# Reloading attention weights one iteration later, and value weights ahead of query and key weights

## The chip, the cores and the metric

The kernel runs on one core of one Trainium2 chip. The metric is the device time of one execution in microseconds (us); the number quoted is a median over runs. The core has five engines that run their own instruction streams and meet at semaphores: TensorE (PE, matrix products), VectorE (DVE), ScalarE (ACT), GpSimd (POOL) and SyncE (SP). DMA transfers are issued from the queues of SP, ACT and POOL and are carried out by 16 DMA engines that all queues share.

## The reference

Four blocks follow each other. The change touches the first alone, an attention block over 8 batches with 16 heads of 64:

```python
h = einsum('od,bdl->bol', Wqkv_i, z1ss[:, :, s:e]) + einsum('od,bdl->bol', Winj_i, u1ss[:, :, s:e])   # i = 0, 1: halves of the columns
q, k, v = split(concatenate(chunks), 3)
score = einsum('bndi,bndj->bnij', q + r_w_bias, k) / 8
prob  = softmax(score)
attn_vec = einsum('bnij,bndj->bndi', prob, v)
x = einsum('od,bdl->bol', Wo, attn_vec) + bo + z1ss
out = (x - mean) * rsqrt(var + eps)
```

Here z1ss is `x` and u1ss is `ctx_2048`, both (8, 256, 512). After it come a recurrent token-mixing block (L1), a decoder layer with two attentions and an MLP (L2), and a non-local block of 1x1 convolutions (L3). All of them are left as they are.

## The kernel before, in words

**Tiling.** `l0_attention` works on pairs of heads (8 pairs, `HP`) and two batches at a time (`LANES` = 2, `TURNS` = 4). One iteration `n` of its loops, from 0 to 63, is one head pair of one batch: `where(n)` gives the turn (n // 16), the pair and the lane. So two neighbouring iterations, an even one and the odd one behind it, share the weights of one head pair.

**Weights.** Each product is made of three terms, from operands that were split into a high and a low part (`w_hi`, `w_lo`). The query and key weights of one head pair are a hi and a lo tile of 1 MB each, in two buffers, `i = pair % 2`. The value weights `wv_hi`, `wv_lo` are of the same size, serve two head pairs (four iterations), and have a single buffer. In the first turn the weights are loaded raw, split on ACT and DVE and stored to scratch memory (`kept_w_hi` and so on). In the three later turns the split weights are loaded back from there, 24 head pairs of `w` and 12 of `wv`, by DMAs that ACT issues: that is `load_w` (L686 to L689) and `load_wv` (L691 to L694), called at L722 to L727.

**Order on TensorE.** In iteration n: `scores(n, (0, 1))` (L453), then the projections of queries and keys of iteration n + 1 (`project`, L419), `scores(n, (2, 3))`, `turn_sums(n - 1)` (L462), `project_out(n - 2)` (L492), `weigh_values(n - 1)` (L478), and, if the pair of n + 1 is even, `project_v(n + 1)` (L437). `project` waits at its first product until both parts of its weights are in: a wait for `w_in[i]` at 32 more than for the load before, 16 for each part. `project_v` waits likewise for `wv_in`. Everything behind such a wait on TensorE waits with it.

**Order on ScalarE.** In iteration n: exponentials of the first half (L576), `queries(n + 1)` (L599), `outputs`, `keys(n + 1)` (L583), `sums(n - 1)`, exponentials of the second half, then the weight loads of this iteration, then `weighed(n - 1)` (L612) and `values(n + 1)` (L592). With t counting head pairs over all turns, `load_w(t, part)` is called at n = 2(t - 2) with the hi part and at n = 2(t - 2) + 1 with the lo part. The tile is needed by `project(2t)`, in TensorE's iteration 2t - 1 = n + 3 as counted from the hi part. `load_wv` brings the hi part at n = 1, 5, 9, ... and the lo part at n = 2, 6, 10, ... (modulo 4: 1 and 2), behind `load_w`.

**Transposed probabilities.** The exponentials are transposed in blocks on DVE (L783) and moved to their place by 64 KB DMAs (`l_probT<-l_prob`, L281), 9 of 16 from SP and 7 from POOL for each half of an iteration. `weigh_values` waits for them.

Of the kernel before, what the change touches and what calls it, by code (L numbers as in the profile page):

```python
# [6 lines left out]
F32 = mybir.dt.float32  # L7
# [11 lines left out]
LANES = 2  # L19
TURNS = B // LANES  # L20
# [3 lines left out]
class Slot:  # L24
# [6 lines left out]
    full = property(lambda s: s.bank["full"])  # L31
# [123 lines left out]
def l0_attention(nc, kept, first, d, x, u, att, x1):  # L155

    D, HP = 64, 8
# [7 lines left out]
    QUADS = HP // 2  # L165
# [7 lines left out]
    def where(n):  # L173

        t, l = n // LANES, n % LANES
        return t // HP, t % HP, l
# [19 lines left out]
    def scratch(name, shape):  # L196
        return nc.dram_tensor(name, shape, F32, kind="Internal").ap()

    w_scratch = [scratch(f"kept_w_{part}", (HP, P, KT, 2, 2, P)) for part in ("hi", "lo")]
    wv_scratch = [scratch(f"kept_wv_{part}", (QUADS, P, KT, 2, 2, P)) for part in ("hi", "lo")]  # L200

    with Phase(nc, "l0") as ph:
        S = ph.slots(plan)
# [4 lines left out]
        wv_hi, wv_lo = [ph.sb(f"wv_{part}", [P, KT, 2, 2, P], F32R) for part in ("hi", "lo")]  # L208
# [23 lines left out]
        w_stored, wv_stored = [ph.sem(f"w_stored{i}") for i in range(2)], ph.sem("wv_stored")  # L232
        w_in, wv_in = [ph.sem(f"w_in{i}") for i in range(2)], ph.sem("wv_in")
# [23 lines left out]
        def full(eng, s):  # L257

            eng.wait_ge(s.full, s.k + 1)
# [24 lines left out]
        def projected(eng, n):  # L284

            full(eng, S[f"v{n}_1"] if where(n)[1] % 2 == 0 else S[f"k{n}"])

        with ph.block() as block:
# [278 lines left out]
            def _(act):  # L567
                def exponentials(n, its):
                    i = 2 * n + its[0] // 2
                    if i >= RING:  # L570
                        half_moved(act, i - RING)
                    for it in its:
                        for h in H2:
                            s = S[f"s{n}_{it}{h}"]
                            act.wait_ge(max_ready, 2 * IT * n + 2 * it + h + 1)
                            act.activation(prob[i % RING][:, :, it % 2, h, :].rearrange("p (q t) s -> p t q s", q=Q),  # L576
                                           s.ap[:, :].rearrange("p (t q s) -> p t q s", t=IT, q=Q), ACT.Exp, bias=nmax[:, n % 2, it, h:h + 1],
                                           accum_out=rsum[:, n % 2, it, h:h + 1]).then_inc(s.drained, 1)

                def keys(n):  # L580
                    s, l = S[f"k{n}"], where(n)[2]
                    full(act, s)
                    act.activation(k_hi[l][:, :], s.ap[:, :], ACT.Copy, scale=SCALE).then_inc(k_hi_ready, 1)  # L583
# [11 lines left out]
                def queries(n):  # L595
                    bp, pair, l = where(n)
                    s = S[f"q{n}"]
                    full(act, s)
                    act.activation(q_hi[l][:, :], s.ap[:, :], ACT.Identity, bias=rb[:, pair:pair + 1]).then_inc(q_hi_ready, 1)  # L599

                def sums(n):
                    s = S[f"r{n}"]
                    full(act, s)
                    act.wait_ge(scaled, n)
                    act.activation(rT[:, :], s.ap[:, :], ACT.Copy).then_inc(s.drained, 1)

                def weighed(n):
                    s = S[f"o{n}"]
                    full(act, s)
                    if n:  # L610
                        act.wait_ge(oT_ready, n)
                    act.activation(oT[:, :], s.ap[:, :], ACT.Copy).then_inc(s.drained, 1)  # L612

                def outputs(n):
                    act.wait_ge(scaled, n + 1)
                    if n:
                        full(act, S[f"w{n - 1}_{RT - 1}"])
                    act.activation(oT_hi[:, :], oT[:, :], ACT.Copy).then_inc(oT_hi_ready, 1)

                def split_x(bp, l):  # L620
                    act.wait_ge(xraw_in, 32 * (bp * LANES + l))
                    if bp:
                        projected(act, LANES * (HP * bp - 1) + l)
                    act.activation(x_hi[l][:, :, :], xraw[:, :, :], ACT.Copy).then_inc(x_hi_ready, 1)

                def split_w(p):
                    act.wait_ge(wraw_in, 16 * p)
                    if p >= 2:
                        projected(act, LANES * (p - 2) + 1)
                        act.wait_ge(w_stored[p % 2], 32 * (p // 2))  # L630
                    act.activation(w_hi[p % 2][:, :, :, :, :], wraw[:, :, :, :, :], ACT.Copy).then_inc(w_hi_ready, 1)

                def split_wv(g):
                    act.wait_ge(wvraw_in, 16 * (g + 1))
                    if g:
                        projected(act, LANES * 2 * (g - 1) + 1)
                        act.wait_ge(wv_stored, 32 * g)
                    act.activation(wv_hi[:, :, :, :, :], wvraw if g else wvraw0, ACT.Copy).then_inc(wv_hi_ready, 1)

                def split_wo():  # L640
                    act.wait_ge(wo_in, 16)
                    act.activation(wo_hi[:, :, :], wo_raw, ACT.Copy).then_inc(wo_hi_ready, 1)

                def bias_rows():
                    s = S["cb"]
                    full(act, s)
                    act.activation(cb[:, :], s.ap[:, 0:RT], ACT.Copy).then_inc(cb_ready, 1)
                    act.wait_ge(cb_ready, 1)
                    act.sem_inc(s.drained, 1)

                def centred():
                    for r in range(RT):
                        full(act, S[f"nc_{r}"])
                    for r in range(RT):
                        s = S[f"nc_{r}"]
                        ins = act.activation(xf[:, r, :], s.ap[:, :], ACT.Square, bias=cb[:, r:r + 1])
                        if r == RT - 1:
                            ins.then_inc(nsq_ready, 1)
                        act.activation(an[:, r, :], s.ap[:, :], ACT.Identity, bias=cb[:, r:r + 1]).then_inc(s.drained, 1)
# [24 lines left out]

                def load_w(t, part):
                    p, i = t % HP, t % 2  # L686
                    full(act, S[f"k{LANES * (t - 2) + 1}"])
                    act.wait_ge(w_stored[i], 32 * QUADS)
                    act.dma_start((w_hi, w_lo)[part][i][:, :, :, :, :].bitcast(F32), w_scratch[part][p]).then_inc(w_in[i], 16)  # L689

                def load_wv(g, part):  # L691
                    projected(act, LANES * 2 * (g - 1) + 1)
                    act.wait_ge(wv_stored, 32 * QUADS)
                    act.dma_start((wv_hi, wv_lo)[part][:, :, :, :, :].bitcast(F32), wv_scratch[part][g % QUADS]).then_inc(wv_in, 16)  # L694

                for h in H2:
                    own = slice(h * RT, (h + 1) * RT)
# [12 lines left out]
                for n in range(HALF):  # L710
                    bp, pair, l = where(n)
                    exponentials(n, (0, 1))
                    if n + 1 < HALF:
                        queries(n + 1)
                    if n > 1:
                        outputs(n - 2)
                    if n + 1 < HALF:
                        keys(n + 1)
                    if n:
                        sums(n - 1)  # L720
                    exponentials(n, (2, 3))
                    t = n // LANES + 2  # L722
                    if HP <= t < TURNS * HP:
                        load_w(t, l)
                    t -= 1 - l
                    if HP <= t < TURNS * HP and t % 2 == 0:
                        load_wv(t // 2, 1 - l)  # L727
                    if n == 0:
                        split_wo()
                    if bp == 0 and l == 0 and pair + 1 < HP:  # L730
                        split_w(pair + 1)
                    if bp == 0 and l == 1 and pair % 2 == 0 and pair + 2 < HP:
                        split_wv(pair // 2 + 1)
                    if pair == HP - 1 and bp + 1 < TURNS:
                        split_x(bp + 1, l)
                    if n == BIAS:
                        bias_rows()
                    if n == CENTRE:
                        centred()
                    if n:  # L740
                        weighed(n - 1)
                    if n + 1 < HALF:
                        values(n + 1)
                    if n == SUMMED:
                        moments()
                    if n == NORMED:
                        normed()
# [2488 lines left out]
```

## Time and profile before

| | |
|---|---|
| median of 3 runs | 3390.04 us (3387.74 to 3392.14) |
| profiled execution, its own time | 3387.74 us |
| its span | 3385.9 us |
| granted TensorE clock, mean | 0.955 |
| busy share of the span | PE 92%, DVE 70%, ACT 51%, POOL 21% |
| DMA | 434.80 MB, mean 128 GB/s |

The span is the time from the first to the last instruction in the trace; the execution's own time is 1.8 us longer. L0 takes the stretch up to about 1250 us, and the weight reloads lie between 283 and 1163 us. In the rows, "PE" is a matrix product and "PEld" a weight load of the array. "ACTq" and "SPq" are DMA issues in the queues of ACT and SP. A bracket at the end of a row says how long the engine was idle before it and what ended the idle time. PEclk is the granted TensorE clock as a share of 2.4 GHz: 1.0 is that level, 0.5 is the level of 1.2 GHz, and what lies between is a mean over the stretch.

### The profile page before, as it was taken

The numbers are of one execution on the slowest core, as the hardware profiler recorded it, in microseconds if no ns is written. First come the engines' busy times: TensorE is split into PE (matmuls) and PEld (weight loads), VectorE is DVE, ScalarE is ACT, GpSimd is POOL, SyncE is SP. The second block draws the span as 40 slices with busy tenths as digits, with TensorE's granted clock in tenths as the row PEclk, the third lists the DMA queues.
The fourth block names the chain that finished last, engine by engine and source line by source line (L and its number), as shares of the span: only waits on it lengthen the run. The fifth ranks groups of instructions, "written<-read, shape, count | busy, mean of one in ns | idle before, by whom it ended". The sixth has DMA issues, their size and how long they took to land. (4 is left out here: it accounts for less than half of the span.)

```text
span 3385.9 us, 55605 instructions
## 1 busy us (share of the span) xinstructions
PE 3102.2 (92%) x20384; PEld 2385.0 (70%) x20384; DVE 2360.7 (70%) x3589; ACT 1741.1 (51%) x4185; POOL 703.0 (21%) x1207
## 2 busy tenths in 40 slices
PE   7899999999999977899999996589999999699998
PEld 6777788778877855566666653478888787588875
DVE  6776776777666755999999998267777888443212
ACT  4445555545544534455555643357777777432222
POOL 2444444454444430000000000011111111000000
PEclk9999999999999988899999997789999999899999
DMA  7668866777775655444455543300011111310004
GB/s 249 212 212 270 253 195 204 222 231 220 210 215 173 197 157 160 113 110 111 113 121 113 118 104 78 118 1 26 26 57 51 43 42 34 116 50 11 15 14 168
DMA packets 179678, 434.80 MB, mean 128 GB/s; under 512 B 52912, under 2 KB 61104, under 8 KB 154960
## 3 DMA queue, kind: packets, MB, share of 16 engines
q1 hardware_dynamic: 120256, 262.17, 27.1%
q10 hardware_dynamic: 28304, 106.09, 8.8%
q0 software_dynamic: 30848, 62.97, 7.4%
q8 instruction: 165, 2.70, 0.3%
q14 instruction: 105, 0.86, 0.1%
HBM read 233.95 MB, written 62.91 MB: 88 GB/s over the span
## 5 line engine op out<-in xcount | busy, mean ns | idle before, releaser
L281 POOL DMA_DIRECT2D l_probT<-l_prob x896 | 441.2, 500 | 252.5 <-DVE l_prob L783 232.8
L761 DVE TENSOR_REDUCE l_nmax<-l_bank 128x1 f32<-128x512 f32 x512 | 316.9, 681 | 199.2 <-PE l_bank L453 199.2
L576 ACT ACTIVATE l_prob<-l_bank,l_nmax 128x512 f32<-128x512 f32 x512 | 344.5, 688 | 151.5 <-DVE l_nmax L761 130.9
L783 DVE STREAM_TRANSPOSE l_prob<-l_prob 128x1024 f32<-128x1024 f32 x256 | 314.4, 1228 | 20.7 <-DVE l_acc L804 9.3
L419 PE MATMUL l_bank<-l_x_hi,l_w_hi 128*128 128x256 f32 x1024 | 297.5, 291 | 24.4 <-DVE l_x_lo L852 11.4
L419 PE MATMUL l_bank<-l_x_hi,l_w_lo 128*128 128x256 f32 x1024 | 290.7, 284 | 0.0
L419 PE MATMUL l_bank<-l_x_lo,l_w_hi 128*128 128x256 f32 x1024 | 290.5, 284 | 0.0
L1822 DVE TENSOR_TENSOR_SCAN l_kv<-l_wx,l_kv 128x2056 f32<-128x2056 f32 x64 | 283.9, 4436 | 3.1 <-DVE l_sxc L1943 1.5
L478 PE MATMUL l_bank<-l_probT,l_v 128*64 128x256 f32 x2048 | 248.8, 397 | 36.2 <-issue 17.1
L2396 ACT ACTIVATE l2a_sc<-l2a_sc,l2a_nmax 128x256 f32<-128x256 f32 x512 | 254.8, 508 | 41.1 <-DVE l2a_nmax L2512 41.1
L478 PEld LDWEIGHTS l_bank<-l_probT,l_v 128*64 128x64 f32 x2048 | 148.1, 142 | 131.5 <-issue 48.0
L419 PEld LDWEIGHTS l_bank<-l_x_hi,l_w_hi 128*128 128x128 f32 x1024 | 197.0, 192 | 47.9 <-issue 38.6
L2512 DVE CUSTOM_DVE_ANT_0 l2a_sc<-l2a_sc,l2a_mb 128x256 f32<-128x256 f32 x512 | 217.0, 484 | 0.0
L419 PEld LDWEIGHTS l_bank<-l_x_hi,l_w_lo 128*128 128x128 f32 x1024 | 197.3, 193 | 0.0
L419 PEld LDWEIGHTS l_bank<-l_x_lo,l_w_hi 128*128 128x128 f32 x1024 | 197.3, 193 | 0.0
L2505 DVE SCALAR_TENSOR_TENSOR l2a_sc<-l2a_bank,l2a_m 128x512 f32<-128x512 f32 x256 | 158.7, 681 | 52.8 <-PE l2a_bank L2268 52.8
L380 POOL TENSOR_TENSOR l_oT<-l_oT,l_rT 128x512 f32<-128x512 f32 x64 | 101.5, 1586 | 402.5 <-ACT l_oT L612 402.5
L2876 DVE TENSOR_TENSOR l2b_h_lo<-l2b_hf,l2b_h_hi 128x512 fp32r<-128x512 f32 x64 | 44.0, 691 | 199.1 <-ACT l2b_h_hi L2819 199.1
L2812 ACT ACTIVATE l2b_hf<-l2b_bank,l2b_b 128x512 f32<-128x512 f32 x64 | 44.0, 688 | 255.2 <-PE l2b_bank L2754 255.2
L1814 DVE TENSOR_TENSOR l_kv<-l_vb,l_ik 128x2048 f32<-128x2048 f32 x64 | 145.9, 2279 | 7.2 <-DMA l_vb<-vd 6.7
L437 PE MATMUL l_bank<-l_wv_hi,l_x_hi 128*128 128x256 f32 x512 | 148.3, 290 | 1.9 <-DVE l_wv_lo L820 1.9
L2279 PE MATMUL l2a_bank<-l2a_ident,l2a_sc 128*128 128x128 f32 x1024 | 133.2, 277 | 16.7 <-DVE l2a_oT L2525 8.7
(348 smaller groups left out, 7998.8 us busy)
## 6 DMA issues: line engine op xcount, KB each, us to landing
l_probT<-l_prob SPq DMA_DIRECT2D x1152, 64.0 KB, 2.8
l_vb<-vd SPq DMA_DIRECT2D x64, 1024.0 KB
l_probT<-l_prob POOLq DMA_DIRECT2D x896, 64.0 KB, 2.4
l_w_hi<-kept_w_hi ACTq DMA_DIRECT2D x24, 1024.0 KB, 5.6
l_w_lo<-kept_w_lo ACTq DMA_DIRECT2D x24, 1024.0 KB, 5.9
l_wv_hi<-kept_wv_hi ACTq DMA_DIRECT2D x12, 1024.0 KB, 8.5
l_wv_lo<-kept_wv_lo ACTq DMA_DIRECT2D x12, 1024.0 KB, 9.3
kept_w_hi<-l_w_hi SPq DMA_DIRECT2D x8, 1024.0 KB, 10.0
```

The source lines that it names most:

```text
L281: eng.dma_start(probT[i % RING][r * SQ:(r + 1) * SQ, g, :, :, :, :], prob[i % RING][g * SQ:(g + 1) * SQ, r * IT:(r + 1) * IT, :, :, :]).th ...
L419: mm = pe.matmul(s.ap[:, c * ROWS:(c + 1) * ROWS], a[:, kt, c, g, :], b[:, kt, c * ROWS:(c + 1) * ROWS], start=m == 0, stop=m == 3 * KT - 1)
L437: mm = pe.matmul(s.ap[:, at], a[:, kt, jt * P:(jt + 1) * P], b[:, kt, c, :, :], start=m == 0, stop=m == 3 * KT - 1)
L478: mm = pe.matmul(s.ap[own, f * ROWS:(f + 1) * ROWS], v[l][:, pair % 2, j, own], half[:, :, :, j, h, :], start=j == 0, stop=j == IT - 1)
L576: act.activation(prob[i % RING][:, :, it % 2, h, :].rearrange("p (q t) s -> p t q s", q=Q), s.ap[:, :].rearrange("p (t q s) -> p t q s", t ...
L761: dve.tensor_reduce(nmax[:, n % 2, it, h:h + 1], s.ap[:, :], AX.X, ALU.max, negate=True).then_inc(max_ready, 1)
L783: dve.transpose(own, own).then_inc(turned, 1)
L1814: dve.tensor_tensor(kv[n % NK][:, :, 1:ROWS + 1], vb[n % NV][:, :, :], ik[:, ct, :].unsqueeze(1).to_broadcast([P, NJ, ROWS]), ALU.mult).th ...
L1822: dve.tensor_tensor_scan(own, wx[:, :, :].rearrange("p j t -> p (j t)"), own, 0.0, ALU.mult, ALU.add)\
L2396: ins = act.activation(to[:, r, :], to[:, r, :], ACT.Exp, scale=-1.0, bias=nmax[:, k % SC_RING, i, r:r + 1], accum_out=rsum[:, k % SC_RING ...
L2505: dve.scalar_tensor_tensor(out=sc[k % SC_RING][i][:, :, :], in0=s.ap[:, :].rearrange("p (r j) -> p r j", r=RT), scalar=HD ** -0.5, in1=own ...
L2512: dve.tensor_tensor_reduce(out=to[:, r, :], in0=to[:, r, :], in1=own[:, r, :], scale=-1.0, scalar=3.0e38, op0=ALU.add, op1=ALU.min, accum_ ...
```

## The change

Both loads are now issued by one function. The call in iteration n takes t from n - 1 instead of n, so the hi part of `w` goes out in the odd iteration and the lo part in the even iteration after it, each one iteration later than before. Where t is even, the part of `wv` is issued first and the part of `w` behind it in the same iteration. The wait ahead of a load is now the one that `load_wv` had (`projected`), at the last product that read the old weights of that pair of iterations. The number of DMAs and of bytes is the same.

```diff
                 def load_w(t, part):
                     p, i = t % HP, t % 2
-                    full(act, S[f"k{LANES * (t - 2) + 1}"])
+                    projected(act, LANES * (t - 2) + 1)
+                    if i == 0:
+                        act.wait_ge(wv_stored, 32 * QUADS)
+                        act.dma_start((wv_hi, wv_lo)[part][:, :, :, :, :].bitcast(F32), wv_scratch[part][p // 2]).then_inc(wv_in, 16)
                     act.wait_ge(w_stored[i], 32 * QUADS)
                     act.dma_start((w_hi, w_lo)[part][i][:, :, :, :, :].bitcast(F32), w_scratch[part][p]).then_inc(w_in[i], 16)
-
-                def load_wv(g, part):
-                    projected(act, LANES * 2 * (g - 1) + 1)
-                    act.wait_ge(wv_stored, 32 * QUADS)
-                    act.dma_start((wv_hi, wv_lo)[part][:, :, :, :, :].bitcast(F32), wv_scratch[part][g % QUADS]).then_inc(wv_in, 16)
...
-                    t = n // LANES + 2
+                    t = (n - 1) // LANES + 2
                     if HP <= t < TURNS * HP:
-                        load_w(t, l)
-                    t -= 1 - l
-                    if HP <= t < TURNS * HP and t % 2 == 0:
-                        load_wv(t // 2, 1 - l)
+                        load_w(t, 1 - l)
```

Only ScalarE's stream changes; TensorE's has the same products and waits in the same order. The first piece is ScalarE's iteration 12, where the reloads begin. `l0_w_hi0` is the hi tile of query and key weights in buffer 0.

```order
 L576 ACTIVATE l0_prob1,l0_rsum<-l0_bank2,l0_nmax 128x4x4x32
 L576 ACTIVATE l0_prob1,l0_rsum<-l0_bank3,l0_nmax 128x4x4x32
-L689 DMA l0_w_hi0<-kept_w_hi 128x2048
 L631 ACTIVATE l0_w_hi1<-first_anx 128x2048
 L612 ACTIVATE l0_oT<-l0_bank7 128x512
```

Iteration 12 issued the first reload; now it issues none.

The second piece is ScalarE's iterations 13 and 14, the pattern of all iterations that are 1 and 2 modulo 4.

```order
-L689 DMA l0_w_lo0<-kept_w_lo 128x2048
-L694 DMA l0_wv_hi<-kept_wv_hi 128x2048
+L690 DMA l0_wv_hi<-kept_wv_hi 128x2048
+L692 DMA l0_w_hi0<-kept_w_hi 128x2048
 L612 ACTIVATE l0_oT<-l0_bank7 128x512
...
 L576 ACTIVATE l0_prob2,l0_rsum<-l0_bank2,l0_nmax 128x4x4x32
 L576 ACTIVATE l0_prob2,l0_rsum<-l0_bank3,l0_nmax 128x4x4x32
-L689 DMA l0_w_hi1<-kept_w_hi 128x2048
-L694 DMA l0_wv_lo<-kept_wv_lo 128x2048
+L690 DMA l0_wv_lo<-kept_wv_lo 128x2048
+L692 DMA l0_w_lo0<-kept_w_lo 128x2048
```

The lo tile of buffer 0 moved from the first place of iteration 13 to the second place of iteration 14, behind the lo tile of the value weights.

The third piece is ScalarE's iterations 15 and 16, the pattern of all iterations that are 3 and 0 modulo 4.

```order
 L576 ACTIVATE l0_prob1,l0_rsum<-l0_bank2,l0_nmax 128x4x4x32
 L576 ACTIVATE l0_prob1,l0_rsum<-l0_bank3,l0_nmax 128x4x4x32
-L689 DMA l0_w_lo1<-kept_w_lo 128x2048
+L692 DMA l0_w_hi1<-kept_w_hi 128x2048
 L624 ACTIVATE l0_x_hi1<-l0_xraw 128x2048
...
-L689 DMA l0_w_hi0<-kept_w_hi 128x2048
+L692 DMA l0_w_lo1<-kept_w_lo 128x2048
```

These iterations still issue one load each; it is now that of buffer 1.

## Rows read from the trace of the kernel before

**Rows 1.** The page: busy time and share by engine; PEclk in 40 slices of the span.
```profile
PE 3102.2 (92%) x20384; PEld 2385.0 (70%) x20384; DVE 2360.7 (70%) x3589; ACT 1741.1 (51%) x4185; POOL 703.0 (21%) x1207
...
PEclk9999999999999988899999997789999999899999
```

**Rows 2.** Stage view, 300 to 1220 us: busy us of each engine, PEclk, DMA share, GB/s.
```profile
300.00:1220.00 920.00, 891.10 (x6874) 725.38 (x6872) 658.22 (x906) 467.70 (x1122) 440.53 (x793) 0.99 0.71 211
```

**Rows 3.** Timeline of ScalarE, iteration 38: start us, duration, what.
```profile
763.61 0.33 ACTq L689 DMA_DIRECT2D l_w_hi<-kept_w_hi  x1
...
764.03 0.47 ACTq L694 DMA_DIRECT2D l_wv_lo<-kept_wv_lo  x1
```

**Rows 4.** Timeline of TensorE, the start of iteration 39.
```profile
766.87 0.51 PE L453 MATMUL l_bank<-l_k_hi,l_q_hi 64*128 64x512 f32 x2
...
768.48 0.39 PE L419 MATMUL l_bank<-l_x_hi,l_w_hi 128*128 128x256 f32 x1
```

**Rows 5.** Tile view of kept_wv_lo, 320 to 1225 us: loads, their time to landing.
```profile
L694 ACTq DMA_DIRECT2D l_wv_lo<-kept_wv_lo x12: 389/446/990, 326.3 to 1148.4; - x12
...
DMA to landing us min/median/max: 8.3/9.3/11.4
```

**Rows 6.** Tile view of kept_w_hi, 305 to 1225 us, the same.
```profile
L689 ACTq DMA_DIRECT2D l_w_hi<-kept_w_hi x23: 326/327/345, 325.9 to 1148.0; - x23
...
DMA to landing us min/median/max: 5.0/5.7/7.4
```

**Rows 7.** Timelines of ScalarE and TensorE: iterations 14, 50 and 54, their last loads and next projections.
```profile
326.29 0.44 ACTq L694 DMA_DIRECT2D l_wv_lo<-kept_wv_lo  x1
331.71 0.36 PE L419 MATMUL l_bank<-l_x_hi,l_w_hi 128*128 128x256 f32 x1 [0.93 <-issue]
979.57 0.39 ACTq L694 DMA_DIRECT2D l_wv_lo<-kept_wv_lo  x1
987.03 0.39 PE L419 MATMUL l_bank<-l_x_hi,l_w_hi 128*128 128x256 f32 x1
1069.60 0.39 ACTq L694 DMA_DIRECT2D l_wv_lo<-kept_wv_lo  x1
1082.03 0.39 PE L419 MATMUL l_bank<-l_x_hi,l_w_hi 128*128 128x256 f32 x1
```

**Rows 8.** The same, iteration 40: a lone load and the next projection.
```profile
798.99 0.33 ACTq L689 DMA_DIRECT2D l_w_hi<-kept_w_hi  x1
809.79 0.38 PE L419 MATMUL l_bank<-l_x_hi,l_w_hi 128*128 128x256 f32 x1
```

**Rows 9.** Timeline of TensorE: waits of weigh_values for moved probabilities.
```profile
283.57 3.26 PE L478 MATMUL l_bank<-l_probT,l_v 128*64 128x256 f32 x16 [2.26 <-issue]
290.26 2.27 PE L478 MATMUL l_bank<-l_probT,l_v 128*64 128x256 f32 x12 [3.43 <-DMA l_probT<-l_prob]
414.94 1.95 PE L478 MATMUL l_bank<-l_probT,l_v 128*64 128x256 f32 x16 [2.20 <-issue]
419.11 1.08 PE L478 MATMUL l_bank<-l_probT,l_v 128*64 128x256 f32 x8 [2.22 <-DMA l_probT<-l_prob]
704.39 1.95 PE L478 MATMUL l_bank<-l_probT,l_v 128*64 128x256 f32 x16 [2.23 <-issue]
708.97 1.30 PE L478 MATMUL l_bank<-l_probT,l_v 128*64 128x256 f32 x10 [2.63 <-DMA l_probT<-l_prob]
```

**Rows 10.** Timeline of TensorE: two longer waits.
```profile
204.50 1.12 PE L478 MATMUL l_bank<-l_probT,l_v 128*64 128x256 f32 x4 [5.28 <-issue]
1003.21 0.50 PE L492 MATMUL l_bank<-l_oT_hi,l_wo_hi 128*128 128x512 f32 x1 [3.82 <-ACT first_anx L659]
```

**Rows 11.** Stage view: the 8 us behind idle gaps of 5.28, 3.82 and 2.22 us.
```profile
204.50:212.50 8.00, 8.00 (x50) 5.80 (x51) 3.45 (x4) 5.11 (x10) 1.43 (x1) 0.72 0.32 75
1003.21:1011.21 8.00, 7.80 (x48) 5.04 (x49) 3.13 (x4) 1.70 (x3) 0.82 (x1) 0.79 0.18 50
419.11:427.11 8.00, 8.00 (x66) 7.05 (x68) 0.00 (x0) 1.27 (x3) 5.25 (x9) 1.00 0.66 177
```

## The prediction

> **What bounds the kernel now.** I read the page first. TensorE is busy for 92% of the span, the next engine, VectorE, for 70% [rows 1]. The chain of waits at the end lies in the last block, far from the change, so I asked the stage view for the stretch of the reloads. From 300 to 1220 us TensorE works 891.1 of 920 us, at a granted clock of 0.99, and the DMA engines are 71% busy [rows 2]. So TensorE is the bound there, with 28.9 us of idle time in the whole stretch, and a stall put into its stream moves everything behind it. No wait of TensorE in this stretch is ended by a weight reload. The question is only how early each reload lands, and how much of that lead the change spends.
>
> For that I read the timelines of ScalarE and TensorE side by side at one ordinary iteration that is 2 modulo 4, number 38. ScalarE issues the reload in first place at 763.61 and the one in second place at 764.03 [rows 3]. TensorE begins iteration 39 with its scores at 766.87 and the projection at 768.48 [rows 4]. From the second issue to the projection it is 768.48 - 764.03 = 4.45 us. The tile view says what a reload in second place needs: 8.3 to 11.4 us, median 9.3, over twelve of them [rows 5]. One in first place or alone needs 5.0 to 7.4, median 5.7 [rows 6]. Before, the tile in second place is the lo part of the value weights, wanted only in `project_v` at the end of iteration 39, behind the projection, the second scores and the weighing, so the 4.45 us hurt nobody.
>
> **The change part by part.** No DMA is added or dropped but for the two ends (below), and the number of bytes in each iteration is the same. What changes is which tile lies in which place.
>
> *Iterations 2 modulo 4* (14, 18, ... 58: twelve). The second place now holds the lo part of the query and key weights of buffer 0. `project` of iteration n + 2 wants it, and that is TensorE's next projection, the one 4.45 us away. TensorE must wait for it, since both parts count towards one wait. Behind it in its queue stand the projection, the second scores, the weighing, everything. I assume that the landing time belongs to the place and not to the tile: same size, same queue, same moves of probabilities beside it. The stall is landing minus lead:
> - seven iterations (18, 22, 26, 34, 38, 42, 58) have the lead of 4.45: 9.3 - 4.45 = 4.85 us each, 33.95;
> - three (14, 30, 46) have 331.71 - 326.29 = 5.42, since TensorE is held there a little by another operand [rows 7]: 3.88 each, 11.64;
> - iteration 50 has 987.03 - 979.57 = 7.46 [rows 7]: 1.84;
> - iteration 54 has 1082.03 - 1069.60 = 12.43 [rows 7]: none.
> Together 47.4 us. With the shortest landing in all (8.3) it is 7 x 3.85 + 3 x 2.88 + 0.84 = 36.4, with the longest (11.4) 7 x 6.95 + 3 x 5.98 + 3.94 = 70.5.
>
> *Iterations 0 modulo 4.* The lo part of buffer 1 goes out alone, one iteration before its use. Here `project_v` stands between, and the lead is 809.79 - 798.99 = 10.8 us [rows 8] against at most 7.4 for a lone load [rows 6]: hidden, with 3.4 us to spare. *Iterations 1 and 3 modulo 4* now issue hi parts, wanted an iteration later still: hidden. The value weights move to first place and land sooner, which nobody waits for: nothing gained.
>
> *The clock.* A stall of TensorE costs more than itself. After it has stood idle for 5.28 us or 3.82 us [rows 10], the granted clock over the next 8 us is 0.72 and 0.79, that is partly at the level of 1.2 GHz; after two idle gaps of about 2.2 us close together it stays at 1.00 [rows 9, 11]. All of that stretch is bound by the products, so the work lost is 8 x (1 - 0.72) = 2.2 us and 8 x (1 - 0.79) = 1.7 us. I give 2.2 to each of the seven stalls of 4.85, 1.7 to each of the three of 3.88, and nothing to the short one: 15.4 + 5.1 = 20.5. Bounds: nothing at all, and 2.2 for all eleven, 24.6.
>
> *Given back.* In two places TensorE waits soon after such a stall for probabilities that are still being moved: 2.20 + 2.22 us at 415 to 419, behind iteration 18, and 2.23 + 2.63 at 704 to 709, behind iteration 34 [rows 9]. Those moves are issued by SP and POOL after transposes that TensorE's stall does not hold up, so they end at the same moment, and TensorE, arriving 4.85 us later, finds them done. Minus 9.3. Bounds: 0 and 9.3.
>
> *The two ends.* Iteration 12 no longer issues 1 MB. There TensorE waits 3.43 us for moved probabilities at 290.26 [rows 9], with that load in flight beside the moves. The wait may shrink by anything between nothing and all of it, with the 1.7 us of clock behind it: 0 to 5.1. I take 2, since stores of split weights are in flight there too. Iteration 60 gets one lone load more, with the lead of 10.8: nothing.
>
> The wait ahead of the loads costs nothing: it names products that ScalarE has already had results of (its copies of keys and values).
>
> *Sum.* 47.4 + 20.5 - 9.3 - 2.0 = 56.6 us. The profiled execution took 3387.74 us (span 3385.9 and 1.8 around it), so it would take 3444.3. The median shown is 2.3 above that execution: **3447 us**, 1.7% slower.
>
> A place where the Trainium skill bears on the size: "DMA: Bandwidth & Descriptors", section Bandwidth, has 1 MB into SBUF take 6.15 us of DMA time. As an estimate from that page, two behind each other would take 12.3 us from the first issue, 11.9 from the second, and the stalls would be 7 x 7.4 + 3 x 6.5 + 4.4 = 76. The trace measures 9.3 for the same place, and I go by the trace.
>
> **The rivals.**
>
> *Side by side.* The 16 DMA engines could serve the two reloads of an iteration together, or finish the later one no later, and then the place matters little. With a landing of 5.7 in second place the stalls would be 7 x 1.25 + 3 x 0.28 = 9.6, too short for the clock, less 2.5 given back and 2 at iteration 12: +5, or 3395 us. Against it: over twelve times the second place never landed under 8.3, while the first place never took over 7.4 [rows 5, 6]. The same page of the Trainium skill, section "Queues, rings and completion order", says that completion is not FIFO per issuing engine, which is what this rival needs; the trace shows no pair here that landed out of order. 4%.
>
> *Cheap stalls.* The stalls come but the clock stays at 2.4 GHz, or falls only while TensorE stands idle, and landings are at the short end: 36.4 to 47.4, less 9.3 and 2 to 5: +22 to +36, 3412 to 3426. For it: where idle time comes in pieces the clock stayed up [rows 9, 11]. Against it: single gaps of 3.82 and 5.28 did bring it down. 11%.
>
> *Stalls that grow.* Landings near 11.4, the clock down each time, little given back: +80 and more, 3470 to 3485. For it: DMA engines are 71% busy and the moves of a stalled iteration may bunch with the next loads. 9%.
>
> *Not slower.* One mechanism: the 1 MB taken from iteration 12 shortens the wait at 290.26 by its 3.43 us, with 1.7 of clock, and nothing else stalls: 3385 us. It decides only if the tile in second place lands within 4.45 us of its issue, or if the wait for it is not in TensorE's next projection. The shortest landing of any such load in first place is already 5.0 [rows 6], and the order of the loops puts the wait exactly there. 3%.
>
> **How the numbers follow.** The forecast has 73%, with a range of its own of 3428 to 3468. The difference that a measurement of this kernel can tell from none is about 0.2%, 7 us. Faster by more than that: 1%. Within it: 4%, half of the side-by-side case and most of the last. Slower: 95%. The 8-in-10 range leaves out the two last-named ends: most of the cheap stalls below 3422, most of the growing ones above 3470. So 3422 to 3470.
>
> **What the profile would show.** Right: the waits of TensorE list L419 as held by the DMA of `l_w_lo`, eleven times or so, 4 to 5 us each, 45 to 50 us in all, each at the first projection of an iteration 3 modulo 4; the granted clock of the stretch down from 0.99 to about 0.95; the waits at 415 and 704 gone; the load in second place still landing at about 9.3; VectorE, ScalarE and POOL busy for the same time as before. Wrong in size: `l_w_lo` landing near 6 in second place, or the clock still at 0.99. Wrong altogether: no wait of L419 on a DMA at all. Waits in iterations 1 modulo 4 would mean that the lone loads, too, have lost their cover, which I hold for unlikely at 3.4 us to spare.

## The result, and the profile after

The changed kernel takes 3446.64 us (median of 4 runs, 3442.6 to 3448.65), the kernel before 3388.9 us in the same comparison. The ratio is 1.0168, with a 95% interval of 1.015 to 1.0185: 1.7% slower, or about 57 us. The forecast was 3447. The profiled execution of the changed kernel took 3442.56 us, its span is 3440.5 us.

From the page after: busy time by engine, and PEclk in slices. They answer to [rows 1].

```profile
PE 3115.6 (91%) x20384; PEld 2400.2 (70%) x20384; DVE 2362.2 (69%) x3589; ACT 1742.2 (51%) x4185; POOL 701.2 (20%) x1207
...
PEclk9999999999999998899999998789999999899999
```

TensorE has the same 20384 products and is busy 13.4 us longer, so the same work took longer, while VectorE and ScalarE are busy as long as before, to 2 us. The stage view of 300 to 1220 us, to be laid beside [rows 2], and the waits of TensorE from 300 to 1270 us:

```profile
300.00:1220.00 920.00, 850.10 (x6403) 695.17 (x6403) 617.73 (x848) 437.75 (x1048) 412.85 (x745) 0.96 0.68 203
```

```profile
PE l_bank L419 <- DMA l_w_lo<-kept_w_lo: 54.5, 11, 6.8
PE l_bank L478 <- DVE first_anx L836: 4.6, 1, 4.6
PE l_bank L492 <- ACT first_anx L659: 3.8, 1, 3.8
```

Busy time in that stretch fell from 891.1 to 850.1 us and the granted clock from 0.99 to 0.96. The first wait is new: 11 times the projection of queries and keys stands until the lo part of its weights has landed, 54.5 us in all. The other two were there before. Of four smaller waits that are not shown, one is new: 1.2 us for moved probabilities at 325 us.

How one of them comes about: the timeline of ScalarE in iteration 38, that of TensorE in iteration 39, and the tile view of the one load of `kept_w_lo`. They answer to [rows 3 to 5].

```profile
793.91 0.33 ACTq L690 DMA_DIRECT2D l_wv_lo<-kept_wv_lo  x1
794.27 0.44 ACTq L692 DMA_DIRECT2D l_w_lo<-kept_w_lo  x1
```

```profile
803.15 0.58 PE L419 MATMUL l_bank<-l_x_hi,l_w_hi 128*128 128x256 f32 x1 [4.31 <-DMA l_w_lo<-kept_w_lo]
```

```profile
DMA to landing us min/median/max: 8.8/8.8/8.8
```

The tile issued at 794.27 lands 8.8 us later, at 803.1, and the projection starts at 803.15. Without the wait it would have started 4.31 us sooner.

What a wait leaves behind, from the stage view: the 8 us behind six of the eleven, in order of time (PEclk is the number after POOL's).

```profile
333.87:341.87 8.00, 8.00 (x48) 8.00 (x48) 2.88 (x4) 1.36 (x4) 3.86 (x8) 0.69 0.81 215
412.90:420.90 8.00, 8.00 (x50) 7.87 (x50) 1.44 (x2) 1.21 (x2) 1.95 (x4) 0.72 1.00 243
646.32:654.32 8.00, 8.00 (x54) 7.78 (x56) 5.72 (x8) 4.55 (x11) 6.65 (x14) 0.80 0.63 169
725.37:733.37 8.00, 8.00 (x44) 8.00 (x45) 1.45 (x2) 1.21 (x2) 2.80 (x6) 0.62 0.93 225
957.50:965.50 8.00, 8.00 (x44) 8.00 (x45) 6.12 (x8) 3.99 (x10) 6.44 (x14) 0.62 0.64 170
1034.66:1042.66 8.00, 8.00 (x61) 7.15 (x62) 6.31 (x9) 4.06 (x11) 7.12 (x15) 1.00 1.08 253
```

The six waits ahead of these stretches lasted 5.13, 6.05, 3.66, 6.83, 3.27 and 0.68 us. A fully busy 8 us holds 61 products at a clock of 1.00 and 44 at 0.62. The wait of 0.68 us at 1034.66 left the clock alone; ten others brought it down in part to the level of 1.2 GHz. In the Trainium skill, "TensorE: Matmul & The Clock Gate", section "The HAM clock gate", a throttled clock is the default state and activity releases it; these rows agree, for the drop comes with the idle time and not with any heavier work.

**Where the two traces part.** The start of `turn_sums` (L462) marks each iteration in both traces. The distance between them, after minus before, moves only in a few places:

| iteration | 12 | 13 | 14 to 15 | 18 to 19 | 19 to 20 | 34 to 35 | 35 to 36 | 58 to 59 | 64 |
|---|---|---|---|---|---|---|---|---|---|
| us | 0.1 | -3.4 | +7.8 | +8.1 | -4.7 | +9.5 | -5.1 | +9.0 | 56.8 |

The eleven steps at the stalls add to 73.6 us, the steps down to 13.6, and with the 3.4 at iteration 13 and a few steps of 0.1 us the attention block ends 56.8 us late. The blocks behind it do not change the picture: the spans differ by 54.6, the medians by 57.7 us.

### The profile page after: what moved, and what is told of

Read it like the earlier page. It is cut to its first block and busy times, and to the rows that moved or that the text cites. A ratio compares the mean times of both kernels' runs of the same rounds, so it can differ in the third digit from the quotient of the medians.

```text
span 3440.5 us, 55581 instructions
## 1 busy us (share of the span) xinstructions
PE 3115.6 (91%) x20384; PEld 2400.2 (70%) x20384; DVE 2362.2 (69%) x3589; ACT 1742.2 (51%) x4185; POOL 701.2 (20%) x1207
## 5 line engine op out<-in xcount | busy, mean ns | idle before, releaser
L419 PE MATMUL l_bank<-l_x_hi,l_w_hi 128*128 128x256 f32 x1024 | 307.6, 300 | 75.4 <-DMA l_w_lo<-kept_w_lo 54.5
L419 PE MATMUL l_bank<-l_x_hi,l_w_lo 128*128 128x256 f32 x1024 | 299.8, 293 | 0.0
L419 PE MATMUL l_bank<-l_x_lo,l_w_hi 128*128 128x256 f32 x1024 | 299.0, 292 | 0.0
L419 PEld LDWEIGHTS l_bank<-l_x_hi,l_w_hi 128*128 128x128 f32 x1024 | 207.0, 202 | 99.5 <-DMA l_w_lo<-kept_w_lo 59.2
L419 PEld LDWEIGHTS l_bank<-l_x_hi,l_w_lo 128*128 128x128 f32 x1024 | 207.1, 202 | 0.0
L419 PEld LDWEIGHTS l_bank<-l_x_lo,l_w_hi 128*128 128x128 f32 x1024 | 206.7, 202 | 0.0
```

Of the source, the lines that this page charges most:

```text
L419: mm = pe.matmul(s.ap[:, c * ROWS:(c + 1) * ROWS], a[:, kt, c, g, :], b[:, kt, c * ROWS:(c + 1) * ROWS], start=m == 0, stop=m == 3 * KT - 1)
```

## The experiments

The kernel before had medians of 3391.29, 3392.8 and 3392.35 us in the three comparisons, with single runs from 3384.6 to 3405.9, so the ratios are what counts. Where a trace is read, it is that of one execution. Ten kernels were run.

**1. The same iteration, the other order.** In the changed kernel the two reloads of an iteration change places.

```diff
                 def load_w(t, part):
                     p, i = t % HP, t % 2
                     projected(act, LANES * (t - 2) + 1)
-                    if i == 0:
-                        act.wait_ge(wv_stored, 32 * QUADS)
-                        act.dma_start((wv_hi, wv_lo)[part]...).then_inc(wv_in, 16)
                     act.wait_ge(w_stored[i], 32 * QUADS)
                     act.dma_start((w_hi, w_lo)[part][i]...).then_inc(w_in[i], 16)
+                    if i == 0:
+                        act.wait_ge(wv_stored, 32 * QUADS)
+                        act.dma_start((wv_hi, wv_lo)[part]...).then_inc(wv_in, 16)
```

> The changed kernel, but in the iterations with two reloads the query and key weights go out first and the value weights behind them. Theory of the place (what comes second lands late, whatever tile it is): the lo part of the query and key weights lands about 5.6 us after its issue (4.9 to 8.2, what the tile in first place needed in the changed kernel) against a lead of 4.87, so eleven waits of 0 to 2.6 us, about 10 us in all, hardly any drop of the clock; 3393 us (3386 to 3402). Rival (the whole load of the iteration, or the later iteration itself, makes the tile late): the waits stay near 54 us and the time near 3447.

Measured: 3390.79 us, ratio 1.0001 (0.999 to 1.0013). From the waits of TensorE and the tile view of `kept_w_lo`:

```profile
PE l_bank L419 <- DMA l_w_lo<-kept_w_lo: 13.0, 10, 3.0
```

```profile
DMA to landing us min/median/max: 4.8/5.6/8.4
```

The same bytes, in the same iterations, one iteration later than in the kernel before: nothing is lost. 54.5 us of waits became 13.0, and the landing fell to a median of 5.6. It is the second place that makes the tile late. The wait ahead of the loads is the changed kernel's here too, so that it costs nothing is shown as well. What the 13.0 us cost is hard to see in the total: by the marks of `turn_sums` the attention block ends 5.9 us later than before, of which 1.6 were there from the first iteration on.

**2. Odd head pairs alone one iteration later**, on the kernel before.

```diff
-                    t = n // LANES + 2
-                    if HP <= t < TURNS * HP:
+                    t = (n - 1) // LANES + 2
+                    if HP <= t < TURNS * HP and t % 2:
+                        load_w(t, 1 - l)
+                    t = n // LANES + 2
+                    if HP <= t < TURNS * HP and t % 2 == 0:
                         load_w(t, l)
```

> The kernel before, with only the reloads of odd head pairs (buffer 1) moved one iteration later; even head pairs and the value weights stay where they were. Theory of the place: no query or key tile stands within 4.45 us of its use, so no wait on a reload. Iterations 2 modulo 4 now carry 1 MB instead of 2, so the waits for moved probabilities behind iterations 18 and 34 (4.4 and 4.9 us before) shrink or vanish; 3384 us (3379 to 3390). Rival (issuing a head pair one iteration later is harmful by itself): half of the loss, about 3418.

Measured: 3398.8 us, ratio 1.0019 (1.001 to 1.0029). No wait on a reload appeared, as the first half of the theory says, but the waits that were to shrink grew. The products of `weigh_values` behind iteration 18:

```profile
418.17 2.72 PE L478 MATMUL l_bank<-l_probT,l_v 128*64 128x256 f32 x16 [2.54 <-issue]
425.12 2.40 PE L478 MATMUL l_bank<-l_probT,l_v 128*64 128x256 f32 x10 [4.23 <-DMA l_probT<-l_prob]
```

Against [rows 9], 6.8 us instead of 4.4; behind iteration 34 it was 8.9 instead of 4.9. Iteration 18 had 1 MB less, but iteration 16 had 1 MB more, and there SP stores the finished rows and stands until they have landed: 5.0 us between that store and its next load instead of 3.0. So neither theory held: no reload was waited for, and the kernel is slower by 0.2%. That the place to which the reload moved was more crowded than the one it left fits the rows, but is not shown: the trace of experiment 5, where nothing is changed at these iterations, has 7.8 us behind iteration 18 and 5.5 behind 34, so these waits vary by up to 3 us from one execution to the next.

**3. TensorE kept busy during the stalls.** Ahead of the wait, products that the next projection overwrites.

```diff
+                    if name == "q" and bp and n % 4 == 0 and n not in (52, 56):
+                        s = S[f"q{n}"]
+                        free(pe, s)
+                        for _ in range(26 if n in (32, 40, 48) else 34):
+                            pe.matmul(s.ap[:, 0:ROWS], wo_hi[:, 0, 0:P], wo_hi[:, 1, :], start=True, stop=True)
```

> The changed kernel, with 34 products (26 at iterations 32, 40 and 48) of 128x256 into the bank that the next projection overwrites, put on TensorE ahead of the wait for the reloaded weights, at ten of the eleven places with a wait: TensorE works for 3 to 4 us of the time in which it stood idle. Theory of the clock (22 us of the loss is the clock at 1.2 GHz behind the stalls): the weights land when they did, the idle time left is 0 to 3 us each, the granted clock of 300 to 1270 us rises from 0.96 to about 0.99, and the time falls by about 20 us to 3427 (3420 to 3432). Rival (the clock costs nothing, the stalls alone make the loss): 3447 or a little more.

Measured: 3428.61 us, ratio 1.0111 (1.0092 to 1.013), against 1.0168 for the changed kernel: 0.57%, or 19 us, came back for doing more work. The first product behind the stall of iteration 18, in the changed kernel and then here, and the 8 us behind it here:

```profile
412.90 0.58 PE L419 MATMUL l_bank<-l_x_hi,l_w_hi 128*128 128x256 f32 x1 [6.05 <-DMA l_w_lo<-kept_w_lo]
```

```profile
409.17 0.39 PE L424 MATMUL l_bank<-l_x_hi,l_w_hi 128*128 128x256 f32 x1 [0.97 <-DMA l_w_lo<-kept_w_lo]
```

```profile
409.17:417.17 8.00, 8.00 (x65) 7.33 (x65) 2.76 (x5) 1.80 (x3) 2.73 (x6) 1.00 1.06 258
```

At iteration 18, 0.97 us of idle time is left where 6.05 were, and the clock stays at 1.00, with 65 products where the changed kernel had 50. One stall, behind iteration 38, kept 5.46 us of idle time, since its weights took 13.3 us to land, and the clock behind it was 0.76. By the marks of `turn_sums` the attention block ends 38.1 us late instead of 56.8, so 18.7 us came back. Not all of it need be the clock: over the eleven places the landings were together 3.2 us shorter than in the changed kernel (105.4 us for 108.6). That leaves some 15 to 19 us, so the rival, a clock that costs nothing, is refuted, and the 20.5 us of the prediction are confirmed in size but not to the microsecond.

**4. The reloads 8 us earlier in the same iteration.** In the changed kernel, the call moves from behind the second exponentials to behind the first.

```diff
                     exponentials(n, (0, 1))
+                    t = (n - 1) // LANES + 2
+                    if HP <= t < TURNS * HP:
+                        load_w(t, 1 - l)
                     if n + 1 < HALF:
                         queries(n + 1)
...
                     exponentials(n, (2, 3))
-                    t = (n - 1) // LANES + 2
-                    if HP <= t < TURNS * HP:
-                        load_w(t, 1 - l)
```

> The changed kernel, with the reloads of an iteration issued behind its first exponentials instead of behind its second, some 8 us earlier in the same iteration. Theory of the lead: the tile in second place has 4.45 + 8.3 = 12.7 us, more than the 11.4 of the slowest, so no waits on reloads; 3385 us (3378 to 3392), since the waits for moved probabilities may change either way. Rival (one iteration later is harmful for another reason than the lead, or landing takes longer there): over 3400.

Measured: 3468.49 us, ratio 1.0227 (1.0199 to 1.0255), slower than the changed kernel. The profiled execution, 3479.28 us, is the slowest of the four. The lead did what was expected: no wait on a reload is left. Another took its place. The waits of TensorE from 270 to 1290 us:

```profile
PE l_bank L478 <- DMA l_probT<-l_prob: 57.1, 16, 7.3
PE l_bank L478 <- issue: 14.1, 3, 6.8
```

The page has the moves of probabilities that POOL issues, with the median of their time to landing at the end, in this kernel and then before:

```profile
l_probT<-l_prob POOLq DMA_DIRECT2D x896, 64.0 KB, 5.3
```

```profile
l_probT<-l_prob POOLq DMA_DIRECT2D x896, 64.0 KB, 2.4
```

At the early place the reloads go out beside the moves of the second half of the previous iteration, which `weigh_values` wants a few us later. In iteration 22, for instance, the reloads are issued at 491.86 and 492.23. The DMA view of 490 to 508 us, and the product that waits:

```profile
l_probT<-l_prob SPq DMA_DIRECT2D x16, 64.0 KB, 9.2
l_probT<-l_prob POOLq DMA_DIRECT2D x14, 64.0 KB, 9.4
```

```profile
507.70 2.83 PE L478 MATMUL l_bank<-l_probT,l_v 128*64 128x256 f32 x12 [6.35 <-DMA l_probT<-l_prob]
```

So the place behind the second exponentials is not only late; little is moved just behind it. In the kernel before, where iteration 22 issues its reloads at 473.75 and 474.17, SP and POOL issue 8 moves in the 6 us behind the first of them; here they issue 20. My theory looked at the lead of the reload alone and missed what the reload does to others.

**5. The first reload moved from iteration 12 to 13**, on the kernel before.

```diff
                     t = n // LANES + 2
-                    if HP <= t < TURNS * HP:
+                    if n == 13:
+                        load_w(t, 0)
+                    if HP <= t < TURNS * HP and n != 12:
                         load_w(t, l)
```

> The kernel before, with the first reload (1 MB, issued in iteration 12) moved to iteration 13 and nothing else. Theory: it lay beside moves of probabilities for which TensorE waits at 290 us, so that wait of 3.4 us shrinks to about 1 and one drop of the clock goes, as in the changed kernel, which stood 3.4 us ahead of the kernel before at iteration 13; 3387 us (3384 to 3390) where the kernel before of the same call has its usual 3390. Rival (the stores of split weights alone make that wait): no difference.

Measured: 3391.93 us, ratio 0.9995 (0.9984 to 1.0006): no difference. The trace shows why. By the marks of `turn_sums`, 2.8 us are gained from iteration 12 to 13, and 4.4 lost from 14 to 15, at a wait that was not there before:

```profile
289.86 3.47 PE L478 MATMUL l_bank<-l_probT,l_v 128*64 128x256 f32 x16 [2.97 <-DMA l_probT<-l_prob]
...
330.43 1.93 PE L478 MATMUL l_bank<-l_probT,l_v 128*64 128x256 f32 x8 [3.46 <-DMA l_probT<-l_prob]
```

Iteration 13 now carries 3 MB of reloads, where the kernel before and the changed kernel both have 2. The megabyte was moved, not removed. Experiment 7, with the same edit, shows the same two steps, 3.7 us gained and 4.5 lost. The theory missed this; its rival named the right total for another reason.

**6 and 7. SP freed of its standstill.** The load of the next residual rows goes between the two groups of moves of the following iteration; on the kernel before, and (7) together with the edit of experiment 5.

```diff
                     move(sp, n, 0, MOVES[:BY_SP], moved_sp)
+                    if n > LANES and (n - 1) % (HP * LANES) < LANES:
+                        load_acc(where(n - 1)[0], where(n - 1)[2])
                     move(sp, n, 1, MOVES[:BY_SP], moved_sp)
...
                         store_acc(bp - 1, l)
-                        load_acc(bp, l)
```

> The kernel before, with SP's load of the next residual rows (l_acc) issued between the two groups of moves of the following iteration, so that SP no longer stands still until the store of the old rows has landed (7.9 us at 395 to 403 before). Theory: that standstill makes the waits for moved probabilities behind iterations 18 and 34 (4.4 and 4.9 us); they vanish, and the time falls by about 9 us to 3381 (3377 to 3386). Rival (the DMA engines, full at that time, make the moves late, not the order of SP's queue): the waits stay, 3390.

> Both edits of the two kernels above, on the kernel before. Theory: the gains add, 9 + 3 us; 3378 us (3373 to 3383). Rival: no gain from either, 3390.

Measured: 3399.93 us, ratio 1.0027 (1.0016 to 1.0038), and 3406.74 us, ratio 1.0041 (1.0028 to 1.0053). Both are slower. In the first of them, VectorE now waits for the deferred load:

```profile
422.03 1.29 DVE L805 TENSOR_TENSOR l_acc<-l_bank,l_acc 128x512 f32<-128x512 f32 x2 [4.22 <-DMA l_acc<-in_x]
```

The transposes stand behind it in VectorE's order, and TensorE has one wait of 8.97 us at 429.02 for them where it had two of 2.2. So taking the standstill away in this manner gains nothing; whether the standstill made the waits of before stays open.

**8. One reload at the early place, one at the late.** Experiment 4, with the value weights left behind the second exponentials.

```diff
                     exponentials(n, (0, 1))
                     t = (n - 1) // LANES + 2
                     if HP <= t < TURNS * HP:
                         load_w(t, 1 - l)
...
                     exponentials(n, (2, 3))
+                    if HP <= t < TURNS * HP and t % 2 == 0:
+                        load_wv(t, 1 - l)
```

> The changed kernel, with the query and key weights issued behind the first exponentials and the value weights left behind the second, so that never more than one reload goes out at the earlier place. In the kernel that issued both there, TensorE waited 57 us in 16 places for moved probabilities, and most of these places follow iterations with 2 MB. Theory of the amount (one reload of 1 MB lets the moves through in time, two do not): few waits, 3390 us (3383 to 3402). Rival (any reload at the early place delays the moves): the loss stays above 40 us, over 3430.

Measured: 3447.18 us, ratio 1.0168 (1.0145 to 1.0192). The waits of TensorE from 300 to 1270 us:

```profile
PE l_bank L478 <- DMA l_probT<-l_prob: 40.6, 20, 7.5
PE l_bank L478 <- issue: 14.8, 2, 8.0
```

The total is where the rival put it, over 3430. A single reload of 1 MB at that place delays the moves as well, in some 20 places instead of 16, each by less. But the amount counts too. The loss fell from 2.3% to 1.7%, with intervals that do not overlap, and on the page the moves of POOL land after a median of 3.3 us, between the 2.4 of before and the 5.3 of experiment 4. The marks tell where. Over the two iterations behind 26, 38 and 42, experiment 4 loses 6.8, 6.3 and 4.8 us against the kernel before, and this one 1.4, 2.8 and 0.8. Around iterations 18, 22 and 34 both lose 6 to 10 us.

**9 and 10. The load of x and u out of the crowded stretch**, on the kernel before and on the changed kernel.

```diff
-                    if pair == (0 if bp else HP - 3) and l == 1 and bp + 1 < TURNS:
+                    if pair == (3 if bp else HP - 3) and l == 1 and bp + 1 < TURNS:
```

> The kernel before, with the load of the next turn's x and u (1 MB in two DMAs of SP) moved from iteration 17 (33) to iteration 23 (39), where only 1 MB of reloads goes out. It is needed at iteration 30 (46). Theory (the DMA engines are full from 396 to 420 us and make the moves of probabilities late; taking 1 MB out there lets them through): the waits behind iterations 18 and 34, 9 us together, shrink to 0 to 3; 3383 us where the kernel before has 3391 (ratio 0.9976, 0.996 to 0.999). Rival (SP's standstill for the store of the old rows makes the waits, whatever else is in flight): no difference.

> The changed kernel with the same move of the load of x and u. Theory of the 9 us given back (behind iterations 18 and 34 the stall of the changed kernel only covers a wait that was there before): without those waits there is nothing to give back, so this kernel gains little from the move, 3443 us (3438 to 3447), by shorter landings at iterations 18 and 34 only, and its distance from the kernel before with the same move grows from 57 to about 60 us. Rival (nothing was given back; the two waits vanished for another reason): it gains as much as the other, 8 to 9 us.

Measured: 3389.07 us, ratio 0.9987 (0.9973 to 1.0), and 3445.15 us, ratio 1.0152 (1.0128 to 1.0176). `weigh_values` behind iteration 18, in the first of the two:

```profile
415.11 1.95 PE L478 MATMUL l_bank<-l_probT,l_v 128*64 128x256 f32 x16
419.23 1.95 PE L478 MATMUL l_bank<-l_probT,l_v 128*64 128x256 f32 x16 [2.17 <-DMA l_probT<-l_prob]
```

Of the two waits in [rows 9] the first is gone and the second is as long as it was; behind iteration 34 the same. So 4.4 of 9.3 us went, which is also what the marks show (2.3 and 2.1 us), and half of what was expected. These are rows of one execution, and experiment 2 tells how much such waits vary. The interval reaches 1.0, so this kernel is at best a little faster than the one before, and no version that clearly beats both was found. The comparison on what the stalls give back stays open: the distance between the two kernels with this edit is 56 us, not the 60 that the theory wanted, but the half of the waits that remained leaves too little to tell apart.

## Why the prediction was right, and where it was not

By its own steps:

- *The place of the new wait, its number and its owner*: as forecast. Eleven waits of L419 for `l_w_lo`, none elsewhere; lone loads and hi parts hidden. Experiment 1 shows the cause: with the other order in the same iterations the loss is gone. One reading under this step was too narrow. "5.0 to 7.4" for first place or alone is that of the hi parts in [rows 6]; the lo parts of the kernel before, which also went out first or alone, needed up to 10.3. Their tile view, kept_w_lo from 305 to 1225 us, has:

```profile
DMA to landing us min/median/max: 4.8/5.9/10.3
```

So the cover of the lone loads, 10.8 us, was thinner than the 3.4 us to spare. It held because the twelve that moved to iterations 0 modulo 4 took 4.8 to 7.6 us there.

- *The stalls, 47.4 us*: undersized. The trace has 54.5, in waits of 0.7 to 6.8 us where "4 to 5 us each" was forecast. In three of the places the kernel before waited 0.93 us already [rows 7], so 51.7 are new. The mis-sized term is the one landing time for all places, the median of 9.3; in the changed kernel the median of the twelve is 10.2. The seven places with the short lead are slower than the rest: in the changed kernel they landed after 8.8 to 11.4 us, 10.5 in the mean, and in the trace of before the second place of the same seven iterations had 8.3 to 11.4, 10.0 in the mean. Taken one by one from before, landing minus lead gives 50.5 us. What sets these places apart goes with the traffic beside them: in the changed kernel, from 1 us ahead of the two reloads until the second had landed, 64 KB moves of 1.25 to 1.7 MB were issued in the seven, and of 0.2 to 0.6 MB in iterations 30, 46, 50 and 54, whose second tile landed after 7.8 to 8.2 us. Iteration 14, with 0.9 MB and 11.0 us, does not fit, and no run tests this by itself.
- *The clock, 20.5 us*: 8 x (1 - PEclk) over the eleven stretches behind the waits is 22.8 us. The marks give less: of the 73.6 us in the eleven steps, 51.7 are new waits on weights and 1.2 a wait for probabilities at 325 us, which leaves 20.7. Experiment 3 got 19 us back by removing most of the idle time. So the term was about right, and each single estimate rough: the drop took 1.4 us behind the wait of 6.70 and 3.0 behind that of 3.27. That a wait of about 2.2 us costs no clock, as read from [rows 9, 11], does not hold everywhere either: in experiment 1 the 8 us behind a wait of 2.26 us at 406.90 have a clock of 0.79, those behind one of 1.65 at 552.43 have 1.00.
- *Given back, 9.3 us*: the two pairs of waits for probabilities behind iterations 18 and 34 are gone, and the marks step down by 4.7 and 5.1 there. Undersized all the same: with another 3.8 us in small steps, at iterations 15, 31 and 47 to 49, it came to 13.6. That short waits of before had cover now is likely for these, but not shown. There is luck in the 9.3 as well, since the two pairs differ between executions (experiment 2).
- *The two ends, 2 us*: the gain at iteration 13 was 3.4 us, but 1.2 us of it came back as a new wait at 325 us, which leaves 2.2. Experiment 5 does not test this step: there iteration 13 carries 3 MB, while in the changed kernel it carries 2 as before and the extra megabyte goes out alone in iteration 60, as the step says.
- *The rule of the Trainium skill on bandwidth* ("DMA: Bandwidth & Descriptors", section Bandwidth, as an estimate 11.9 us in second place) was too slow for all twelve places: they landed after 7.8 to 11.4 us.

The sum came out at 56.6 against 56.8 in the trace because a stall term that was 4.3 us too small met an amount given back that was 4.3 us too small as well. That is luck: the mechanism was right, but the total is better than its parts.

The rivals: *side by side* is refuted, since in the 24 pairs of the changed kernel the second tile landed 2.9 to 6.1 us behind the first. *Cheap stalls* fell with the clock rows and experiment 3. *Not slower* did not occur. *Stalls that grow* was nearer than I gave it credit for, in the seven places.

## What to carry to other kernels

Of two equal transfers issued behind each other, the second lands by its place and not by its importance, so the one with the nearer use goes first; here the order of two lines of code was worth 1.7% of the kernel. The lead of a load, from its issue to its use on the bound engine, has to be read for each place where it occurs, and against the landing time of that place, for one median over all places hid 3 us by the rows of before, and 4 by those of after. And when a transfer is moved to gain lead, look at what else is in flight where it goes: twice here an earlier issue turned 54.5 us of waits for weights into waits for something else, of 71 and 55 us.

## What the runs showed of the hardware

- Waits of TensorE of 3 to 7 us, followed by dense products, cost in all about 1.4 times themselves here: 51.7 us of new waits, 20.7 to 22.8 us of lost clock. It is no fixed price for one wait: 3.0 us were lost behind 3.27, 1.4 behind 6.70, and in experiment 1 the clock fell behind one of 2.26 us. Useless products in place of the idle time gave 19 us back.
- Two 1 MB loads issued 0.4 us apart on one queue landed after medians of 5.6 and 10.2 us, with 0.2 to 1.7 MB of small transfers issued beside them. The order swapped with the order of issue.
- 64 KB transfers with medians to landing of 2.4 us from POOL and 2.8 from SP had 9.4 and 9.2 in a stretch of 18 us where 2 MB of reloads were issued beside them.
